# First attention: the order in which the sync engine issues its transfers

## The diff under test

SyncE's list of a step gets another order. `load` is split in two, x and context, put at different places; `reciprocals` is split in two, the write of the reciprocals and the `spread` that reads them back; the shift row of half 1 is issued right behind the values copy of slot 9; the stacks of both halves come later in the step, except for the very first one, which comes earlier; the residual is loaded behind the spread. VectorE's reciprocal moves from slot 5 to slot 7. Each wait of SyncE is followed by a no-operation that counts up a semaphore (`settle`) in more places.

```diff
--- before.py
+++ after.py
@@ -168,14 +168,20 @@
 
                 sp.nop().then_inc(s["settled"], 1)
 
-            def load(b):
+            def load_x(b):
 
                 until(sp, "xn", 2 * b)
+                settle()
                 sp.dma_start(x_t[:], channels(x_in, b)).then_inc(s["xload"], 16)
+
+            def load_context(b):
+
                 until(sp, "ctxsplit", b)
+                settle()
                 sp.dma_start(c_t[:], channels(ctx_in, b)).then_inc(s["cload"], 16)
 
-            load(0)
+            load_x(0)
+            load_context(0)
             for k in MATS[:2]:
                 sp.dma_start(wf[k][:], w["mats"][k].rearrange("(c p) n -> p c n", p=P)).then_inc(s_w[k], 16)
             for k in bq:
@@ -260,56 +275,70 @@
                 sp.wait_ge(s["rden"], b + 1)
                 settle()
                 until(sp, "recld", 32 * b)
+                settle()
                 sp.dma_start(rec_dram.rearrange("h (a n) -> (h a) n", a=8), rden[:]).then_inc(s["recwr"], 16)
+
+            def spread(b):
+
                 sp.wait_ge(s["recwr"], 16 * (b + 1))
+                settle()
                 for c in range(CH):
                     src = rec_dram[8 * c:8 * c + 8].unsqueeze(1).broadcast_to([8, HD, N])
                     sp.dma_start(rb[:, c, :], src).then_inc(s["recld"], 16)
 
             def residual_in(b):
                 until(sp, "store", 16 * b)
+                settle()
                 sp.dma_start(xr[:], channels(x_in, b)).then_inc(s["xrld"], 16)
 
             def store(b):
                 sp.wait_ge(s["m_free"], 2 * b + 2)
+                settle()
                 sp.dma_start(channels(x_out, b), xr[:]).then_inc(s["store"], 16)
 
             def step(b, par):
+                first = fixed(b) and b == -1
+                if has(b - 2):
+                    store(b - 2)
+                if first:
+                    stack(b + 1, 1, 1 - par)
                 if has(b - 1):
                     values_out(b - 1, 3)
-                    gather(b - 1)
-                if has(b - 2):
-                    store(b - 2)
-                if has(b - 1):
-                    residual_in(b - 1)
                 if has(b + 2):
                     swap(b + 2, "q", 0)
                 if has(b - 1):
-                    reciprocals(b - 1)
-                if has(b + 1):
-                    stack(b + 1, 1, 1 - par)
+                    gather(b - 1)
+                if has(b + 3) and not (fixed(b) and b == -3):
+                    load_x(b + 3)
                 if has(b + 2):
                     swap(b + 2, "k", 0)
-                if has(b + 3) and not (fixed(b) and b == -3):
-                    load(b + 3)
-                if has(b + 2):
-                    write(b + 2, "q", 0)
+                if has(b - 1):
+                    reciprocals(b - 1)
                 if has(b):
                     values_out(b, 0)
                     shift_row(b, 1, par)
                 if has(b + 2):
+                    write(b + 2, "q", 0)
+                if has(b - 1):
+                    spread(b - 1)
+                    residual_in(b - 1)
+                if has(b + 2):
                     write(b + 2, "k", 0)
                     swap(b + 2, "q", 1)
-                    stack(b + 2, 0, par)
+                if has(b + 1) and not first:
+                    stack(b + 1, 1, 1 - par)
                 if has(b):
                     values_out(b, 1)
                 if has(b + 2):
                     swap(b + 2, "k", 1)
                     write(b + 2, "q", 1)
+                    stack(b + 2, 0, par)
+                if has(b + 3) and not (fixed(b) and b == -3):
+                    load_context(b + 3)
+                if has(b + 2):
+                    write(b + 2, "k", 1)
                 if has(b):
                     values_out(b, 2)
-                if has(b + 2):
-                    write(b + 2, "k", 1)
                 if has(b + 1):
                     shift_row(b + 1, 0, 1 - par)
 
@@ -584,7 +613,7 @@
                         reduce(mb, r)
                     if t == 0 and has(b - 2):
                         add_residual(b - 2, 1)
-                    if t == 5 and has(b - 1):
+                    if t == 7 and has(b - 1):
                         reciprocals(b - 1)
                     if t == 14 and has(b + 3) and (not fixed(b) or b > -3):
                         moments(b + 3)
```

## What the kernel has to compute

```python
def proj(W, bias, x):
    return jnp.einsum('oi,bin->bon', W, x) + bias[None, :, None]
q = proj(Wq, bq, query).reshape(b, HD, H, n)          # query = layernorm(x)
k = proj(Wk, bk, key).reshape(b, HD, H, n)            # key = value = ctx_2048
v = proj(Wv, bv, value).reshape(b, HD, H, n)
q = rotary(q); k = rotary(k)                          # t * freqs[0] + rotate_half(t) * freqs[1]
scores = jnp.einsum('bdhn,bdhm->bhnm', q, k) / np.float32(np.sqrt(HD))
prob = jax.nn.softmax(scores, axis=-1)
x = jnp.einsum('bhnm,bdhm->bdhn', prob, v)
out = jnp.einsum('oi,bin->bon', Wm, x.reshape(b, d_model, n)) + bm[None, :, None]
...
x = x + jnp.tanh(g_xattn[0]) * out
```

## The kernel as it stood

| | |
|---|---|
| time, median of 3 runs | 3240.7 us |
| profiled execution: its time / its span | 3240.13 us / 3238.3 us |
| TensorE matmul busy | 2517.9 us (78%) |
| VectorE busy | 2073.9 us (64%) |
| ScalarE busy | 1646.1 us (51%) |
| GpSimd busy | 1422.7 us (44%) |
| first score product of the first attention | 93.8 us |
| last score product of the first attention | 1067.5 us |

### One profiled run, no edit

How to read it: one execution, slowest core, us unless ns; L and a number is a source line. 1 busy time by engine, 2 the same in 40 slices (tenths; PEclk the granted TensorE clock), 3 DMA queues, 4 the chain that set the end, 5 groups by cost and what they waited for, 6 DMA issues and landing times. The chain is left out here.

```text
span 3238.3 us, 49506 instructions
## 1 busy us (share of the span) xinstructions
PE 2517.9 (78%) x15736; PEld 1036.6 (32%) x15736; DVE 2073.9 (64%) x2663; ACT 1646.1 (51%) x1906; POOL 1422.7 (44%) x1171
## 2 busy tenths in 40 slices
PE   3878787887887213999956999999999871299998
PEld 0212221221211012444432444444444320155554
DVE  3866776776774296888866554555555414688886
ACT  1656665665666155887841343343434330166665
POOL 6556555645641133555523333424334221166664
PEclk7988998998998656999988999999999985599999
DMA  4354344344432231121132233333333314111121
GB/s 129 103 138 125 108 132 141 117 125 140 121 110 70 96 100 31 59 68 62 59 108 72 78 111 113 101 97 110 110 112 105 87 63 186 46 59 62 61 61 53
DMA packets 271764, 309.85 MB, mean 96 GB/s; under 512 B 39664, under 2 KB 182704, under 8 KB 270384
## 3 DMA queue, kind: packets, MB, share of 16 engines
q1 hardware_dynamic: 271664, 308.59, 31.2%
HBM read 195.70 MB, written 95.42 MB: 90 GB/s over the span
## 5 line engine op out<-in xcount | busy, mean ns | idle before, releaser
L559 DVE TENSOR_REDUCE a_mx<-a_ps_m 128x2 f32<-128x1024 f32 x512 | 624.1, 1223 | 192.4 <-PE a_ps_m L387 191.5
L477 ACT ACTIVATE a_pt<-a_ps_s 128x1024 f32<-128x1024 f32 x512 | 523.9, 1023 | 360.1 <-PE a_ps_s L401 358.7
L2254 DVE TENSOR_REDUCE c_mx<-c_ps_m 128x2 f32<-128x512 f32 x512 | 345.7, 689 | 219.9 <-PE c_ps_m L2002 212.1
L2157 ACT ACTIVATE c_pt<-c_ps_s 128x1024 f32<-128x1024 f32 x256 | 262.2, 1025 | 349.6 <-PE c_ps_s L2029 349.6
L401 PE MATMUL a_ps_s<-a_qst,a_kst 49*128 49x512 f16 x1024 | 209.8, 406 | 191.7 <-DMA a_qst<-a_shift 132.4
L2381 POOL TENSOR_TENSOR c_ob<-c_ob,c_rb 128x1024 f32<-128x1024 f32 x16 | 37.7, 2354 | 579.0 <-DMA c_rb<-c_recip 544.4
L412 PE MATMUL a_ps_o<-a_pt,a_vt 128*32 128x512 f32 x2048 | 291.1, 642 | 0.7 <-ACT a_od L464 0.4
L2000 PE MATMUL c_ps_m<-c_kst,c_qst 96*128 96x512 f16 x512 | 199.5, 390 | 37.2 <-DVE c_mx L2254 35.8
L1633 POOL TENSOR_TENSOR fint_it<-fint_g,fint_v 128x512 f32<-128x512 f32 x128 | 163.2, 1275 | 141.9 <-ACT fint_g L1474 106.0
L401 PEld LDWEIGHTS a_ps_s<-a_qst,a_kst 49*128 49x128 f16 x1024 | 50.0, 93 | 541.5 <-ACT a_pt L477 358.9
L1253 POOL TENSOR_TENSOR fmx_it<-fmx_it,fmx_inv 128x2560 f32<-128x2560 f32 (+2 forms) x35 | 144.8, 4137 | 173.8 <-DVE fmx_inv L1191 173.8
(11 more groups left out here) (221 smaller groups left out, 4948.6 us busy)
## 6 DMA issues: line engine op xcount, KB each, us to landing
a_values<-a_od SPq DMA_DIRECT2D x64, 256.0 KB, 2.4
c_values<-c_od SPq DMA_DIRECT2D x64, 256.0 KB, 3.1
a_qst<-a_stack_q SPq DMA_DIRECT2D x192, 64.0 KB, 2.7
a_kst<-a_stack_k SPq DMA_DIRECT2D x192, 64.0 KB, 2.8
c_qst<-c_stack_q SPq DMA_DIRECT2D x192, 64.0 KB, 2.1
a_x_t<-x SPq DMA_DIRECT2D x16, 512.0 KB, 4.9
a_c_t<-ctx SPq DMA_DIRECT2D x16, 512.0 KB, 5.6
a_swp_q<-a_raw_q SPq DMA_DIRECT2D x64, 128.0 KB, 2.1
```

Of the source, the lines that this page charges most:

```text
L477: nc.scalar.activation(pt[k % 2][:, 2 * pr:2 * pr + 2, :], ps_s[:], ACT.Exp, scale=SCALE).then_inc(s["ex"], 1)
L559: nc.vector.reduce_max(mx[:, qc, c, :, j % PR], ps_m[r % 2][:], axis=AX.X).then_inc(s["red"], 1)
L2157: nc.scalar.activation(pt[k % 2][:], ps_s[k % 2][:].rearrange("p e (r n) -> p (e r) n", n=S), ACT.Exp, scale=SCALE).then_inc(s["ex"], 1)
L2254: nc.vector.reduce_max(mx[:, qc, j:j + PAIRS + 1:PAIRS], ps_m[r % 2][:], axis=AX.X).then_inc(s["red"], 1)
```

## Expected

The prediction took TensorE's wait for the second shift row to bound each batch: 132 us plus about 1 us each for slow slots, 145 us, less 15 us for new waits; 3240.7 - 130 = 3110 us, range 3080 to 3160.

## Measured

The edit saved 3.9% of the run time.

The changed kernel takes 3115.03 us (median of 4 runs, 3110.9 to 3122.25) against 3240.48 us before (4 runs): ratio 0.9614, 95% interval 0.9589 to 0.9639, faster by 125 us.

What follows compares the result with a forecast made beforehand.

Steps and rivals of the forecast that it cites:

- the hole before slot 16: First attention: TensorE idles 9.40 us before slot 16 for the second shift row; removing it in 14 batches gains 132 us.
- The slow slots behind the hole, 1 us each: First attention, the two slots after the idle time come 2.8 and 2.0 us apart; about 1 us a batch regained.
- The first half's row already arrives in time: First attention, batch start: the shift row of half 0 was taken to need no gain, only half 1's being late.
- the way to slower that the prediction named: SyncE's new order blocks elsewhere, a hole as long returning at each batch start: 16 times 11 us, 3270 us; slower 0.04.
- The write of the last key piece: SyncE's list: the first half's shift row might be held behind this write, the foremost suspect for a slower kernel.
- The charge for new small waits, 1 us a batch: First attention: late stacks and context, the gather behind the first swap, and GpSimd's work cost 15 us, taken off the gain.
- the fear that GpSimd would not fit into 51 us: First attention: GpSimd, 58 of 100 us busy, must fit its work and waits on swaps into a 51 us batch.

## Afterwards

### Why the prediction was right in its time, and wrong in its cause

**The time.** Forecast were 3110 us, in a range of 3080 to 3160, and 0.93 for faster; 3115.03 us came, ratio 0.9614. The agreement is in part luck. The forecast took the gain from one wait alone, and it came because the change had moved more than that; and of the 129.2 us between the two profiles only 116.4 lie in the first attention, 12.8 behind it in code that did not change.

**The main cause, as measured.** In each batch three engines waited for transfers that SyncE issued late from one list: TensorE for the shift row of half 1 at slot 16 (132.4 us over the stage), VectorE for x at slot 14 (103.0 us; it computes no further maximum until x is there), GpSimd for the swaps of q and k (125.2 and 89.5 us, beside some 36 us of work a batch). Two things stood in front of them in the list: a wait of some 5 us for the store to land, ahead of the residual's load, and 12 stack issues taking 5.5 us (419.48 to 424.97 in the traced batch). The row, x and the swap of k stood behind both, the first swap of q behind the store's wait alone. The waits lay over each other, and each was by itself nearly enough to hold the batch near 61 us. With the row alone moved ahead of the stack the kernel took 3226.8 us (ratio 0.9999); with the row and x 3206.2 us (0.9931); with the row, x and the swaps, which took the residual's load out of their way too, 3087.8 us (0.9550). In the changed kernel, putting the row back behind the stack gave 3216.0 us (0.9967), putting x back 3279.2 us (1.0157). Moving only the two things in front gave 3128.8 us (0.9689).

**The step that failed.** The prediction named the hole before slot 16 as the difference between a batch of 62 us and one of 51 to 52, and the sum took its 14 times 9.5 us as the gain of a row that arrives early. The hole was real, and it is gone; but a row that arrives early, with nothing else, gained nothing, for VectorE's wait for x came out from under it as a hole of 9 us before slot 18: with the row alone moved, the time stayed at 3226.8 us (ratio 0.9999). The trace of before had it: VectorE stood 7.8 us for x while TensorE stood 9.4 us for the row. The sum came out because the same list change also freed x and the swaps, which the prediction told of only as things in the row's way, or not at all.

**The slow slots behind the hole, 1 us each.** They were there: after TensorE had stood idle for 9.4 us, the granted clock was 0.50 from 435 to 437 us, the lower of its two levels (1.2 instead of 2.4 GHz), and 1.00 again from 439.1 us; two score matmuls took 0.61 us instead of 0.39. The granted clock over the score stretch rose from 0.91 to 0.96, and to 0.97 in the run with row, x and swaps moved. So the mechanism held; the 1 us was not measured by itself, and part of it came back behind the new holes (after the 2.77 us before slot 0 the clock was again 0.50, and the next score product came 2.8 us later).

**"The first half's row already arrives in time."** True before, false after. The change put the half-0 stack and the context in front of that row too, and 14 waits, 36.5 us in all, appeared before slot 0. This is the way to slower that the prediction named, in a small form: the order blocks SyncE elsewhere. The write of the last key piece, which the prediction suspected, was not what held it in the changed kernel: SyncE waited 5.9 us in all for key pieces there. With the half-0 stack alone moved earlier the waits for the row fell to 8.4 us and the kernel to 3072.8 us (0.9523); SyncE then stood 77.5 us for key pieces, the last of them ahead of the row, so the suspected order is what holds the row next, at little cost.

**The charge for new small waits, 1 us a batch.** It was 2.6 us a batch at slot 0 (36.5 / 14), mis-sized by more than a factor of 2. Of the fear that GpSimd would not fit into 51 us, nothing came: its waits on the swaps fell from 214.7 to 39.3 us, and with the half-0 stack moved earlier the 15 full batches took 50 to 54 us, though GpSimd waited 177.3 us for the spread reciprocals there.

**The tail.** Not in the sum: 4.6 us came from behind the last score product, where the residual's load had kept the reciprocals' write waiting for the store (1074.76 to 1080.58 us in the kernel before).

**Waiting on the issuing engine.** The store took over 5 us from issue to the residual's issue, a 32 KB write of reciprocals 2.7 us to land (median). The Trainium skill, "DMA: Bandwidth & Descriptors", section "Two DMAs through the same engine are not ordered", has it that the issuing engine must wait on the first transfer's semaphore before it issues a dependent one. The kernel does so. The runs show the price where one engine issues everything, for all that stands behind such a wait is held with it: with the residual's load alone moved behind the spread the kernel took 3190.2 us, ratio 0.9893.

What stays open: which of the two swaps held GpSimd more was not told apart, nor how much of the gain of moving the swaps and the residual's load (3206.2 to 3087.8 us) was GpSimd's and how much the row's. Five batches of the kernel with row, x and swaps moved still have a hole of 1.3 to 2.8 us before slot 16. Its trace shows that the row is issued 1.5 to 2.7 us after its copy there and used 6.2 to 8.6 us after its issue, so most of that time lies in the transfer and not in the list; what slows the transfer was not tested.

### What to carry to other kernels

When one wait of a pipelined loop is removed, ask of every other engine whether it was waiting at the same time and when it would be needed next; the gain of removing one is bounded by the next. Idle time that ends inside the hole of the bottleneck is not harmless, it is the next hole. In a list of transfers issued by one engine, look for what stands in front of the urgent ones, a wait for a landing or a burst of issues, and move that back past the point where all of them are served; one such move here was worth 1.1% where moving a single urgent transfer ahead was worth nothing. Ask, too, what the new order puts in front of a transfer that was in time before.

### What the runs showed of the hardware that was not expected

- Two waits of 9.4 us (row) and 7.8 us (x) that overlap cost one; with the first taken away the second grew to 9.2 us, and the batch kept its length (62.1 against 62.3 us, from 407.59 to 469.92).
- A shift row of 2 x 4 KB took 4.1 us from issue to use (420.12 to 424.25) when it went out behind 12 stack transfers, the context, the key write and a values copy, 2.5 us (401.29 to 403.83) with the stack and the context further ahead, and 5.3 us (429.01 to 434.28) in the kernel before; TensorE stood waiting for it each time. As its 8 KB are the same each time, what else is in flight is the likely cause; the three differ in that.
- One unchanged stage of 890 us differed by up to 16 us between profiles of kernels that differ only in an earlier stage (887 to 903 us); a difference of that size behind the changed part is not to be counted as an effect of the change.
